# A placement change in an attention and frequency-product pipeline: split, projection and last products moved

## What was changed

- Query-key split: the first two of the four operations stay with the product; the third and fourth now each have a place of their own. In even steps the remainder after the first part is written back into the bank instead of to the tile `rest`, so the bank is held until the fourth operation. The even steps' products move from places 0 and 5 to places 1 and 12.
- Even steps' projection products move from places 10 and 12 to 8 and 10.
- The scaling and the addition that finish an attention half, made together at place 1 before, are made at 1 and 3.
- In odd steps the last group of frequency products is made whole at place 50 (before: half at 50, half at 51), and the first value product moves from place 50 to 51. One fc1 product moves from 29 to 30, and two pieces of the third group from 31 and 32 to 32 and 34.

```diff
-SPLIT_LAG = 2
+QK_SECOND_AT = [[(4, 14), (6, 16)], [(5, 13), (7, 15)]]
-ACT_TURN, DVE_TURN = 30, 51
+ACT_TURN, DVE_TURN = 30, 50
-DONE_AT = 1
+DONE_AT, ADD_AT = 1, 3
-QK_AT = [[(0, 0), (1, 1)], [(0, 3), (2, 3)]]
-PROJ_AT = [[(2, 2), (3, 0)], [(1, 3), (2, 1)]]
+QK_AT = [[(0, 1), (3, 0)], [(0, 3), (2, 3)]]
+PROJ_AT = [[(2, 0), (2, 2)], [(1, 3), (2, 1)]]
-V_AT = [[(12, 2), (12, 2)], [(12, 2), (13, 2)]]
+V_AT = [[(12, 2), (12, 2)], [(12, 3), (13, 2)]]
-          [(7, 0), (7, 1), (10, 0), (10, 3), (11, 0), (11, 2)]]
+          [(7, 0), (7, 2), (10, 0), (10, 3), (11, 0), (11, 2)]]
-          [(7, 3), (8, 0), (8, 3), (9, 0), (9, 2), (9, 3)],
-          [(12, 2), (12, 2), (12, 2), (12, 3), (12, 3), (12, 3)]]
+          [(8, 0), (8, 2), (8, 3), (9, 0), (9, 2), (9, 3)],
+          [(12, 2), (12, 2), (12, 2), (12, 2), (12, 2), (12, 2)]]
...
-            def split(j, n, second):
+            def split(j, n, s, op):
...
-                if not second:
+                left = rest if s else bank
+                if op == 0:
...
-                    nc.vector.scalar_tensor_tensor(rest[:], bank[:], ROOT_SCALE, parts[:, 0, at], ALU.mult,
+                    nc.vector.scalar_tensor_tensor(left[:], bank[:], ROOT_SCALE, parts[:, 0, at], ALU.mult,
                                                    ALU.subtract).then_inc(split_step, 1)
+                elif op == 1:
+                    dve.wait_ge(split_step, step + 2)
+                    nc.vector.tensor_copy(parts[:, 1, at], left[:]).then_inc(split_step, 1)
                 else:
-                    dve.wait_ge(split_step, step + 2)
-                    nc.vector.tensor_copy(parts[:, 1, at], rest[:]).then_inc(split_step, 1)
                     dve.wait_ge(split_step, step + 3)
-                    nc.vector.tensor_tensor(parts[:, 2, at], rest[:], parts[:, 1, at],
+                    nc.vector.tensor_tensor(parts[:, 2, at], left[:], parts[:, 1, at],
                                             ALU.subtract).then_inc(split_step, 1)
...
+            def add_finished(j, hf):
...
+                        if m == 0 and h == ADD_AT and (attn if hf else post):
+                            add_finished(j, 0) if hf else add_finished(j - 1, 1)
...
-                        before = divmod(HEADS * c + h - SPLIT_LAG, HEADS)
-                        if early and before in QK_AT[s]:
-                            split(j, QK_AT[s].index(before), True)
+                        for op, places in enumerate(QK_SECOND_AT[s]):
+                            if early and HEADS * c + h in places:
+                                split(j, places.index(HEADS * c + h), s, op + 1)
...
                     if kind == "qk":
-                        pe.wait_ge(split_step, 8 * (j - dj + 2) + (4 * n + 2))
+                        held = 2 if (s - dj) % 2 else 4
+                        pe.wait_ge(split_step, 8 * (j - dj + 2) + (4 * n + held))
```

More of the change, by code:

```diff
@@ L1281, in finish @@
                 at, half = slice(HALF * hf, HALF * hf + HALF), 2 * j + hf
-                flat = att[:].rearrange("p a b -> p (a b)")
                 dve.wait_ge(pv_done, NT * (half + 1))
@@ L1285, in finish @@
                 nc.vector.tensor_tensor(norm[:, at], pv_ps[:], norm[:, at], ALU.mult).then_inc(norm_step, 1)
+            def add_finished(j, hf):
+                at, half = slice(HALF * hf, HALF * hf + HALF), 2 * j + hf
+                flat = att[:].rearrange("p a b -> p (a b)")
                 dve.wait_ge(norm_step, 2 * half + 1)
@@ L1337, in read_out @@
                 if kind == "qk":
-                    split(j, n, False)
+                    split(j, n, s, 0)
                     return
@@ L1435, in _, with bank_free @@
             last_job, last_s = [None], [None]
-            def bank_free(j, q):
+            def bank_free(j, q, s):
                 if last_job[0] is not None:
@@ L1447, in job @@
                 if piece == 0:
-                    bank_free(j, q)
+                    bank_free(j, q, s)
                 at = slice(HALF * (n % 2), HALF * (n % 2) + HALF)
```

## The program it belongs to

```python
def attention(x, qkv_w, proj_w, pe_w):
    qkv = conv1x1(x, qkv_w).reshape(b, NUM_HEADS, 2 * KEY_DIM + HEAD_DIM, n)
    q, k, v = jnp.split(qkv, [KEY_DIM, 2 * KEY_DIM], axis=2)
    attn = jax.nn.softmax(jnp.einsum('bhdn,bhdm->bhnm', q, k) * SCALE, axis=-1)
    out = jnp.einsum('bhdj,bhij->bhdi', v, attn).reshape(b, c, h, w)
    out = out + dwconv3x3(v.reshape(b, c, h, w), pe_w)
    return conv1x1(out, proj_w)

def fmffn(x, fc1_w, fc1_b, cw, fc2_w, fc2_b):
    t = gelu(einsum('bhwc,oc->bhwo', t, fc1_w) + fc1_b)      # 340 channels
    f = jnp.fft.rfft2(t in 4x4 windows, norm='ortho') * complex(cw)
    t = jnp.fft.irfft2(f, s=(4, 4), norm='ortho')
    return einsum('bhwo,co->bhwc', t, fc2_w) + fc2_b

for i in range(3):
    bf = bf + attention(bf, ...)
    bf = bf + fmffn(bf, ...)
```

## The kernel as it stood

| | before |
|---|---|
| median of three runs | 4826.96 us |
| profiled execution | 4820.08 us |
| its span | 4818.3 us |
| granted TensorE clock, mean | 0.97 |
| TensorE busy | 4081.1 us (85%) |
| VectorE busy | 3807.7 us (79%) |
| ScalarE busy | 3717.1 us (77%) |
| GpSimd busy | 2391.1 us (50%) |

### Profiler output for the unedited kernel

The page is one execution under the profiler, slowest core; times in us unless marked ns, Lnnn a source line. Parts: engine busy times, 40 slices in busy tenths (PEclk is TensorE's granted clock), DMA queues, the critical chain, the costliest instruction groups (busy, mean ns, idle before and its releaser), DMA issues.

```text
span 4818.3 us, 70239 instructions
## 1 busy us (share of the span) xinstructions
PE 4081.1 (85%) x17522; PEld 1466.7 (30%) x17522; DVE 3807.7 (79%) x4863; ACT 3717.1 (77%) x6655; POOL 2391.1 (50%) x3621
## 2 busy tenths in 40 slices
PE   3797788888888888888888888888888888888887
PEld 1233222332332233233223323322332332233233
DVE  7895388888878888887888888788888878888833
ACT  1221389889888988988898898889888888988941
POOL 5400003447536644754664475466447546644764
PEclk9898799999999999999999999999999999999988
DMA  5324322212112121221212121221312122121145
GB/s 213 123 112 183 115 50 53 47 28 40 34 30 44 26 48 28 43 60 31 43 25 47 27 47 28 37 38 25 75 27 47 28 35 40 25 47 27 21 154 199
DMA packets 128904, 283.43 MB, mean 59 GB/s; under 512 B 31088, under 2 KB 37744, under 8 KB 121712
## 3 DMA queue, kind: packets, MB, share of 16 engines
q1 hardware_dynamic: 128624, 280.95, 24.3%
HBM read 189.76 MB, written 91.10 MB: 58 GB/s over the span
## 4 chain that ended last, share of the span: by engine, by line
PE 28%; issue 21%; POOL 15%; DVE 13%; ACT 10%; DVEq 1%; ACTq 0%; POOLq 0%; DMA 0%; SPq 0%
PE bank L1506 8%; POOL z L1064 6%; PE pv_ps L1538 6%; ACT max_ps L1223 5%; PE max_ps L1553 5%; POOL tmp L1064 4%; PE s_ps L1524 4%; DVE neg_max L1293 4%; ACT prob L1213 4%; PE bank L1488 3%; POOL hid L1064 3%; DVE att L1331 3%; POOL z L1116 2%; DVE hid L1383 1%; PE bank L1457 1%
## 5 line engine op out<-in xcount | busy, mean ns | idle before, releaser
L1293 DVE TENSOR_REDUCE neg_max<-max_ps 128x1 f32<-128x1024 f32 x1536 | 1867.0, 1217 | 335.7 <-PE max_ps L1553 324.7
L1213 ACT ACTIVATE prob<-s_ps 128x512 f32<-128x512 f32 x3072 | 1766.5, 625 | 397.7 <-PE s_ps L1524 392.4
L1223 ACT ACTIVATE max_ps<-max_ps,neg_max 128x1024 f32<-128x1024 f32 x1536 | 1713.9, 1116 | 90.5 <-DVE neg_max L1293 88.0
L1524 PE MATMUL s_ps<-q_st,k_st 99*128 99x512 bf16 x3072 | 1164.7, 387 | 31.7 <-DMA q_st<-rows_scratch 7.1
L1553 PE MATMUL max_ps<-k_st,q_st 96*128 96x512 bf16 x3072 | 937.0, 387 | 288.3 <-ACT max_ps L1223 264.8
L1538 PE MATMUL pv_ps<-prob,v_t 128*32 128x512 f32 x6144 | 829.6, 612 | 1.0 <-ACT prob L1213 1.0
L1116 POOL TENSOR_TENSOR z<-tmp 128x256 f32<-128x256 f32 x144 | 101.0, 727 | 1393.6 <-DVE tmp L1391 1391.7
L1524 PEld LDWEIGHTS s_ps<-q_st,k_st 99*128 99x128 bf16 x3072 | 297.0, 97 | 1050.5 <-ACT prob L1213 813.9
L1331 DVE SCALAR_TENSOR_TENSOR att<-v,w_pe,att 128x496 f32<-128x496 f32 (+3 forms) x768 | 586.2, 763 | 0.1
L1064 POOL TENSOR_TENSOR tmp<-hid 128x512 f32<-128x512 f32 (+1 forms) x288 | 328.7, 1196 | 511.1 <-ACT hid L1198 496.7
L1506 PE MATMUL bank<-z,w_fc 128*128 128x256 f32 (+3 forms) x2304 | 515.6, 359 | 50.4 <-DVE v L1359 24.8
(11 more groups left out here) (131 smaller groups left out, 3793.9 us busy)
## 6 DMA issues: line engine op xcount, KB each, us to landing
parts_scratch<-parts SPq DMA_DIRECT2D x48, 768.0 KB, 3.9
q_st<-parts_scratch SPq DMA_DIRECT2D x288, 128.0 KB, 6.7
k_st<-parts_scratch SPq DMA_DIRECT2D x288, 128.0 KB, 7.2
xa<-in_x SPq DMA_DIRECT2D x32, 1024.0 KB, 7.6
norm<-inv_scratch SPq DMA_DIRECT2D x384, 64.0 KB, 2.0
x_scratch<-xa SPq DMA_DIRECT2D x16, 1024.0 KB, 4.1
x<-x_scratch SPq DMA_DIRECT2D x12, 1024.0 KB, 5.5
fc_freq_scratch<-fc_f SPq DMA_DIRECT2D x3, 3072.0 KB, 9.9
```

The costliest lines, as they stand in the source:

```text
L1213: nc.scalar.activation(prob[c % 2][:, h, :], s_ps[i % 2][:], ACT.Exp).then_inc(prob_ready, 1)
L1223: nc.scalar.activation(max_ps[unit % 2][:], max_ps[unit % 2][:], ACT.Exp, bias=neg_max[:, odd, unit:unit + 1], accum_out=row_sum[:, odd, u ...
L1293: nc.vector.tensor_reduce(neg_max[:, odd, unit:unit + 1], max_ps[unit % 2][:], op=ALU.max, axis=AX.X, negate=True).then_inc(max_ready, 1)
L1524: nc.tensor.matmul(s_ps[i % 2][:], k_st[u][0:KS, h, P * m:P * m + P], q_st[u][0:KS, h, HALF * hf:HALF * hf + HALF], start=True, stop=True) ...
```

## Timing with the edit

About level: a run takes 0.33% less time than it did.

The changed kernel takes 4813.31 us (4801.72 to 4823.51, 13 runs) against 4829.44 us (4819.65 to 4838.02, 13 runs) for the kernel before: a ratio of 0.9967, 95% interval 0.9956 to 0.9977, or 16 us faster. The forecast was 4797 us, a gain of 30 us on the 4826.96 us that it started from, nearly twice the measured one. In single executions the difference scatters, and the profiled ones are 18.4 us apart (4820.08 and 4801.72 us).

The account below looks back on a forecast made before the run. VectorE was taken to bound early even steps with bunched work; PSUM operand (0.6 to 1.1 us) and spreading (0.3 to 1.2) gave 0.9 to 2.3 us a pair, 1.25 taken, times 24: 30 us off 4826.96, so 4797 us (4758 to 4832).

Parts of the forecast that it names:

- VectorE's bunched work: Early in even steps VectorE is busy 4.93 of 5 us, yet has 1.37 us idle ten microseconds later.
- the two terms: Even steps: 0.6 to 1.1 us from the PSUM operand plus 0.3 to 1.2 us from spreading, in each pair of steps.
- The first term: Even steps: fourth split operation reading PSUM falls from 1.27 to about 0.7 us; net 0.6 to 1.1 us saved, on the path.
- The second: Even steps: spread operations fill VectorE's later idle time, saving 0.3 to 1.2 us more per pair of steps.
- the sum: Both even-step savings together: 0.9 to 2.3 us in each of 24 pairs; 1.25 us taken, giving 30 us.
- The last frequency products, counted as nothing: Place 50: whole products drop TensorE's 1.96 us wait for the value copy, but ScalarE stays full, so no gain.
- The start of odd steps: Before odd place 13: GpSimd's transform sets the end, TensorE already waits up to 1.1 us; smoother VectorE work only lengthens that.
- The way to a slower kernel: Held bank and query-key product at place 1 make TensorE, then ScalarE wait 1.5 us or more per pair: about 4845 us.
- the lower end of the range: Whole kernel: the fastest time the prediction allowed, 4758 us.
- the largest saving of the sum: Even steps: at most 2.3 us in each of 24 pairs of steps, 55 us.

## Looking back

### Why the prediction was right in direction and too large

**Where the gain comes from.** The forecast said that early in even steps VectorE bounds the kernel and that its work there is bunched, not too much, so that spreading the query-key work would gain time. Spreading it is the main cause of the measured gain. Two kernels that differ from each other only in the places of the even steps' query-key products and their split took 4802.2 us (0.9950 of the kernel before) with them spread and 4830.0 us (1.0012) with them back: nothing of the gain was left. But VectorE's bunched work was only a part of the reason. Places 0 to 7 of even steps (a place is one block of scores and its exponential, 64 in a step) went from 10.62 to 9.10 us. Of this 0.74 us went at places 4 and 6, where ScalarE had waited for VectorE's maxima, and the 0.40 at place 4 belongs to the attention addition: with that alone put back beside the scaling, place 4 took 2.00 us again. The larger part, 0.85 us, went at places 0 and 5, where ScalarE had waited for scores that TensorE made behind a query-key product. Place 1, to which the first product moved, lost only 0.07 us. VectorE itself is busy 5.00 of 5 us in the stretch early in the even step, for 4.93 before.

**The size of the two terms.** The forecast gave 0.6 to 1.1 us a pair of steps to the operand in PSUM and 0.3 to 1.2 us to the spreading. The third and fourth split operation did change about as worked out, from means of 0.59 and 1.26 us in even steps to 0.68 and 0.68. But none of this was on the path: with only the remainder back in SBUF the kernel took 4802.2 us, no slower than with it in the bank, and a pair of steps took 166.45 us against 166.41 (both without the places at TensorE's lower clock, as are all sums of places here). In that kernel the two operations took 0.71 and 0.90 us, so about half of the shortening came with their new places and not with the operand. What VectorE saved by the operand, the longer hold of the bank used up: the projection at place 8 waited 0.43 us, and the place took 2.14 us, 1.57 with the remainder in SBUF. The first term should have been zero. The second was under-sized: the spreading of the query-key work made a pair 1.39 us shorter (167.84 to 166.45 us, both with the remainder in SBUF). By luck the two errors cancelled, and even steps got 1.54 us shorter in all, near the 1.25 us that the sum had taken.

**What the sum left out.** The step that failed is that the sum ended with the even steps. It gave no term and no reason for two product pieces and one fc1 product that moved to later places in the odd step, where two pieces now lie side by side: odd places 32 to 39 went from 10.12 to 10.78 us, and putting only those three back made a pair 0.47 us shorter, though the time of that kernel, 4810.3 us, can't be told from 4813.3. The odd step as a whole got 0.54 us longer, so 1.54 became 1.01 us a pair. In the averaged steps of the two profiled executions TensorE's lower clock took about 0.3 us more of a pair in the changed kernel (61 us at the lower level, 51 before), which leaves 0.67 us, or 16 us in 24 pairs. Whether that part holds for other executions is not shown: over the whole layer stage the same two had 72 and 75 us at the lower level.

**The last frequency products, counted as nothing.** They were not nothing, in both directions. The forecast read that making them together at place 50 drops a wait of 1.96 us; that was the wait of a weight load, the product itself had waited 1.12 us, and what came of it is 0.17 us at place 51. Their earlier end lets GpSimd start its inverse transform 2.5 us earlier; a small VectorE cast at odd place 55 then takes 0.67 us where it took 0.17, and place 57 takes 1.23 us for 0.70. With these products alone put back, odd place 57 was as short as before, yet even places 32 to 63 were 0.78 us longer, and a pair 0.49 us longer in all, though not the measured time (4809.9 us). So by its places this part was worth more later than it cost here. Why the even step's later places gain from it was not isolated. Nor was the largest gain of one place, 2.81 to 1.57 us at place 36 of even steps, where ScalarE had waited 1.17 us for a maximum behind the addition: with the addition alone put back it took 2.03 us, with the last products alone 1.69, and no run put back both.

**The start of odd steps.** The forecast said that GpSimd's transform sets the end there, and that smoother VectorE work would only lengthen TensorE's wait. The wait did grow, from 1.1 to 1.4 us at most, but odd places 0 to 16 still got 0.37 us shorter, so the bound was not a hard one. Places 8 and 9 fell from 3.32 to 2.86 us: ScalarE no longer waits there for VectorE's maximum. The odd steps' third and fourth split operation have places of their own too, which is the likely reason; no run put that back alone.

**The way to a slower kernel.** The forecast feared the held bank and the query-key product behind the value products at place 1. Place 1 rose from 1.32 to 1.39 us, and the held bank made place 8 take 0.57 us more than it does with the remainder in SBUF: the mechanism exists and stays far below the 1.5 us named. The 4845 us given for it doesn't follow either: 1.5 us in 24 pairs is 36 us, which gives 4863 us with the whole saving lost. In the same way the lower end of the range, 4758 us, lies below the 4772 us that the largest saving of the sum, 55 us, would give.

### What to carry to other kernels

In a pipeline where several in-order engines take turns, ask how much work of one engine falls between two things that the others wait for: moving the second half of the work seven places away was worth more than making one of its operations half as long. Ask it of each engine that the work occupies: here TensorE's product stood in the way as much as VectorE's operations. Price every moved piece of a change, also those that look like tidying, at the place where it lands. When the slot of a shared buffer is held longer to make an operation cheaper, charge the next user's wait against the saving.

### What the runs showed of the hardware

A short pause of one engine can be followed by a second cost. With the two late split operations together, the places without a low clock summed to 0.10 us less a pair than in the changed kernel, yet the kernel took 4829.8 us for 4813.3: TensorE paused behind VectorE (busy 0.45 of 2 us), the granted clock then went from 1.00 to 0.50, the level of 1.2 GHz, and a pair with those places took 168.43 us for 167.60. The mean granted clock was lower in every one of its ten runs (0.960 to 0.964) than in any of the changed kernel's thirteen (0.965 to 0.971), and 13 of its 34 stretches at the lower level began at places 6 to 8 of even steps, behind the pause, for one of 20. The Trainium skill, TensorE: Matmul & The Clock Gate, Part 1, says that the clock follows how busy TensorE has been recently and lists two levels, 1.2 and 2.4 GHz; the granted clock of 1.00 before the pause and 0.50 after it agrees.

The length of a small VectorE operation goes with where GpSimd's operations stand beside it: the same cast of 16 columns took 0.17 us in one alignment and 0.67 in another, in 21 of 24 odd steps each, and returned to 0.17 when only the last frequency products were moved back, with which GpSimd's inverse transform starts 2.5 us later.
